# A decoder layer on eight cores: GpSimd splits a pair's value weights ahead of its output weights, and the rounded values get a second buffer

## The chip, the cores and the metric

One Trainium2 chip, eight cores, one program on all of them. Each core computes half of one sequence (256 of 512 tokens, four sequences) and needs nothing from the others. The metric is device time in microseconds of the slowest core, lower is better.

## The reference, cut to what matters

A decoder layer with post-norm: multi-head latent attention, cross attention over 64 context rows, and a mixture of experts with two shared ones, each added to its input and layer-normalised. The change lies in the first attention alone:

```python
q = rms_norm(x @ wq_a, q_a_norm_w) @ wq_b            # 16 heads of 128
ckv = x @ wkv_a
c, k_pe = ckv[..., :128], ckv[..., 128:]
kv = rms_norm(c, kv_a_norm_w) @ wkv_b                # per head: 64 for the keys, 128 values
k_nope, v = kv[..., :NOPE], kv[..., NOPE:]
scores = einsum('bhqd,bhkd->bhqk', qs, ks) * SCALE
attn = softmax(scores, axis=-1)
out = einsum('bhqk,bhkd->bhqd', attn, v)
return out.transpose(0, 2, 1, 3).reshape(b, t, H * VD) @ wo
```

## The kernel before

Every float32 operand of a matmul is split in two: `_hi` is the value rounded to the matmul's format (written by ScalarE as a copy), `_lo` is what the rounding left (a subtraction on VectorE or GpSimd). A product is three matmuls: hi by hi, hi by lo, lo by hi (`three`).

The attention phase goes head by head through 16 periods; two heads are a pair with common weights. In period n TensorE turns the probabilities of head n (line 458) and computes the scores of head n+1 in turns (441), then adds the output projection of head n-2 to `Y` (`output`, 493, six matmuls of 512 columns), makes the values of head n-1 (`values`, 483, three matmuls of 256 columns), projects queries or keys of a later pair (409, 421), and weighs the latents with the probabilities of head n (`weigh`, 472, twelve matmuls). The values are made from the weighed latents: `latent` in bank `M` goes to `ol_hi` (ScalarE, 728) and `ol_lo` (VectorE, 959); `values` multiplies them by the value weights into bank `TR[0]`; `keep_values` rounds them to `o_hi` (ScalarE, 734), `split_values` takes `o_lo` (VectorE, 964), and `output` multiplies them by the output weights. Each engine's program is written out by hand, in order; semaphores carry the dependences. VectorE's period is: `pT_lo` and the row maximum twice (954, 937), the probabilities (942, 949), `o_lo`, `ol_lo`; in some periods `less_means`, `add_up` and `take_means` (1022, 1026) centre the context keys `k_sel` and the cross attention's query weights in `stage`, in SBUF.

A pair's value and output weights are one tile `wvo`, 1280 columns: 256 of values (two heads of 128), then 1024 of output weights. SP loads it in two buffers in turn (`load_vo`). ScalarE rounds it in two halves of 640 columns (line 702): the first at the end of period 2j-1, the second in the middle of period 2j. GpSimd takes `wvo_lo` of all 1280 columns in one operation in period 2j (`split_vo`, 1128), which waits for both halves; `wvo_lo_kept` counts pairs. `values(2j)` comes in period 2j+1, for the last pair in period 15, and `output(2j)` a period later. Around it GpSimd's order is: `q_lo` of pair j+1 (250), `split_vo(j)`, `wqk_lo` of pair j+3 (1123), in the odd period the rotation of queries (238, 240, 245), then `xwq_lo` (1164) in periods 9, 11, 13 and 15, and in period 13 the wide value tiles `v_wide`, `vb_hi`, `vb_lo` (1170 to 1178).

`o_hi` and `o_lo` have one buffer, so `keep_values(n)` waits until `output(n-1)` is done (`y_done`, which counts tiles, two a head). Behind the last period TensorE's order is:

```python
turn_context_keys()
output(H - 2, (0,))
values(H - 1)
output(H - 2, (1,))
output(H - 1)
fill(LN_FILL)
```

Then VectorE and ScalarE normalise `Y`, GpSimd makes `kb_hi` and `kb_lo` (1184), TensorE turns the result (603), and the cross phase begins (line 1340).

Of the kernel before, what the change touches and what calls it, by code (L numbers as in the profile page):

```python
# [8 lines left out]
ACT = mybir.ActivationFunctionType  # L9
ALU = mybir.AluOpType  # L10
# [3 lines left out]
P = 128  # L14
B, T, D = 4, 512, 512
SHARES = CORES // B
NQ = T // SHARES
TT = T // P
QT = NQ // P
# [3 lines left out]
H, DK, ROPE, NOPE, VD = 16, 128, 64, 64, 128  # L23
# [8 lines left out]
VO_W = 2 * VD + 2 * D  # L32
# [52 lines left out]
def f32(ap):  # L85
    return ap.bitcast(F32)
# [26 lines left out]
def three(hi_lo_lhsT, hi_lo_rhs):  # L113

    (lh, ll), (rh, rl) = hi_lo_lhsT, hi_lo_rhs
    return [(lh, rh), (lh, rl), (ll, rh)]

def attention_phase(nc, kept, dram):
# [7 lines left out]
    with ExitStack() as ctx:  # L126
        m = Memory(nc, ctx)
# [40 lines left out]
        wvo_raw = m.sb("wvo_raw", [P, 2, VO_W])  # L168
        wvo_hi, wvo_lo = m.split("wvo", [P, 2, VO_W])
# [6 lines left out]
        probs = m.sb("probs", [P, QT, T])  # L176
        pT_hi, pT_lo = m.split("pT", [P, TT, NQ])
        ol_hi, ol_lo = m.split("ol", [P, NQ])
        o_hi, o_lo = m.split("o", [P, NQ])
        neg_max = m.sb("neg_max", [P, 2, QT])  # L180
        total = m.sb("total", [P, 2, QT])
        inv = m.sb("inv", [P, 2, QT])
# [29 lines left out]
        latent, value = M[:, 0:NQ], TR[0][:, 0:NQ]  # L212
# [42 lines left out]
        @block.sync  # L255
        def _(sp):
            def load_qk(j):

                if j >= 2:
                    sp.wait_ge(s["wqk_lo_kept"], j - 1)  # L260
                sp.dma_start(wqk_raw[:, j % 2, :], dram["wqk"][j]).then_inc(s[f"wqk_loaded{j % 2}"], 16)

            def load_vo(j):
                if j >= 2:
                    sp.wait_ge(s["wvo_lo_kept"], j - 1)
                sp.dma_start(wvo_raw[:, j % 2, :], dram["wvo"][j]).then_inc(s[f"wvo_loaded{j % 2}"], 16)

            def swap(j):

                sp.wait_ge(s["q_kept"], j)  # L270
                if j > 1:
                    sp.wait_ge(s["q_turned"], j)
                else:
                    sp.wait_ge(s["first_q"], 4)
                for e, r in ((0, NOPE), (1, 0)):
                    for a, b in ((r, r + HALF), (r + HALF, r)):
                        sp.dma_start(q_swap[a:a + HALF, e, :], q_raw[b:b + HALF, e, :]).then_inc(s["q_swapped"], 16)

            def load_x(u, tiles):
                sp.dma_start(x_in[:, tiles, :], dram["x"].rearrange("(t p) d -> p t d", p=P)[:, tiles, :])\  # L280
                  .then_inc(s[f"x_loaded{u}"], 16)

            def copy_rotated_keys():

                sp.wait_ge(s["abT_hi_kept"], 5)
                sp.wait_ge(s["abT_lo_kept"], 5)
                for part in (k_hi, k_lo):
                    for e, r in ((0, NOPE), (1, 0)):
                        sp.dma_start(f32(part[r:r + ROPE, 1, e, :]), f32(part[r:r + ROPE, 0, e, :])).then_inc(s["keys_copied"], 16)

            wa = dram["wa"].rearrange("(k p) n -> p k n", p=P)
            sp.dma_start(wa_raw[:, 0:DT // 2, :], wa[:, 0:DT // 2, :]).then_inc(s["wa_loaded"], 16)
            sp.dma_start(wa_raw[:, DT // 2:, :], wa[:, DT // 2:, :]).then_inc(s["wa_more_loaded"], 16)
            load_x(0, slice(0, 1))
            load_x(1, slice(1, 2))
            sp.wait_ge(s["rows_set"], 1)
            sp.dma_start(rows_raw[0:BIASES, :], dram["xrows"]).then_inc(s["x_loaded2"], 16)
            load_x(2, slice(2, TT))
            load_qk(0)
            sp.dma_start(norm_w[:, :], dram["norm_w"]).then_inc(s["small_loaded"], 16)  # L300
            load_qk(1)
            sp.dma_start(ktab[:, :, :, :], dram["rope_tok"]).then_inc(s["small_loaded"], 16)
            sp.dma_start(tab[:, :, :, :], dram["rope_T"]).then_inc(s["tab_loaded"], 16)
            for dst, name in ((ctx_in[:, :], "ctx"), (ln_wb[:, :, :], "xln_wb"),
                              (head_mask[:, :, :], "head_mask"), (vmask[:, :, :], "vmask")):
                sp.dma_start(dst, dram[name]).then_inc(s["context_loaded"], 16)
            load_vo(0)
            wkv = dram["xwkv"].rearrange("(k p) j n -> p k j n", p=P)
            sp.wait_ge(s["xT_done"], TT)
            sp.dma_start(xwkv, wkv[:, :, 0:2, :]).then_inc(s["stage_loaded"], 16)  # L310
            load_qk(2)
            load_qk(3)
            for g in range(2):
                sp.dma_start(v_in[g], wkv[:, :, 2 + g, :]).then_inc(s["v_loaded"], 16)
            load_vo(1)
            swap(1)
            copy_rotated_keys()
            for j in range(2, PAIRS):

                if j + 2 < PAIRS:  # L320
                    load_qk(j + 2)
                swap(j)
                load_vo(j)
                if j == 4:
                    sp.wait_ge(s["kv_done"], 1)
                    sp.dma_start(stage[:, :, :], dram["xwq"].rearrange("(k p) n -> p k n", p=P))\
                      .then_inc(s["stage_loaded"], 16)
            sp.wait_ge(s["xwq_lo_kept"], DT)
            sp.dma_start(stage[:, :, :], dram["xwo"].rearrange("(k p) n -> p k n", p=P)).then_inc(kept["xwo_loaded"], 16)

        @block.tensor
        def _(pe):
# [141 lines left out]

            def values(n):
                j, o = n // 2, n % 2 * VD
                pe.wait_ge(s["wvo_lo_kept"], j + 1)
                pe.wait_ge(s["ol_lo_kept"], n + 1)

                pe.wait_ge(s["pT_lo_kept"], min(QT * (n + 1) + 1, QT * H))  # L480
                for i, (lhsT, rhs) in enumerate(three((wvo_hi[:, j % 2, o:o + VD], wvo_lo[:, j % 2, o:o + VD]),
                                                      (ol_hi[:, :], ol_lo[:, :]))):
                    mm = pe.matmul(value, lhsT, rhs, start=i == 0, stop=i == 2)
                mm.then_inc(s["o_done"], 1)

            def output(n, tiles=tuple(range(QT))):
                j, o = n // 2, 2 * VD + n % 2 * D
                pe.wait_ge(s["o_lo_kept"], n + 1)
                for t in tiles:
                    for i, (lhsT, rhs) in enumerate(three(  # L490
                            (o_hi[:, t * P:(t + 1) * P], o_lo[:, t * P:(t + 1) * P]),
                            (wvo_hi[:, j % 2, o:o + D], wvo_lo[:, j % 2, o:o + D]))):
                        mm = pe.matmul(Y[t][:, :], lhsT, rhs, start=False, stop=n == H - 1 and i == 2)
                    mm.then_inc(s["y_done"], 1)
# [42 lines left out]
            def period(n):  # L537
                for t in range(QT):
                    turn(n, t)
                    if n + 1 < H:  # L540
                        scores(n + 1, t)
                    if n == t == 0:
                        k_project(1)
                if n == 1:
                    q_project(2)
                if n in KV_PERIODS:
                    project_ctx(KV_PERIODS.index(n))
                if n >= 2:
                    output(n - 2)
                if n:  # L550
                    values(n - 1)
                after_ctx(n)
                if n and n % 2 == 0 and n // 2 + 2 < PAIRS:
                    q_project(n // 2 + 2)
                if n > 1 and n % 2 == 1 and n // 2 + 2 < PAIRS:
                    k_project(n // 2 + 2)
                weigh(n)
                if n == 1:
                    k_project(2)
# [47 lines left out]
        def _(act):  # L607
# [121 lines left out]

            def keep_values(n):  # L730
                act.wait_ge(s["o_done"], n + 1)
                if n:
                    act.wait_ge(s["y_done"], QT * n)
                act.activation(o_hi[:, :], value, ACT.Copy).then_inc(s["o_hi_kept"], 1)

            def first_period():

# [128 lines left out]
        def _(dve):  # L866
# [94 lines left out]

            def split_values(n):
                dve.wait_ge(s["o_hi_kept"], n + 1)
                dve.tensor_tensor(o_lo[:, :], value, f32(o_hi[:, :]), ALU.subtract).then_inc(s["o_lo_kept"], 1)

            def period(n):
                split_turned(n, 0)
# [9 lines left out]
                if n and n < H - 1:  # L977
                    split_values(n - 1)
# [107 lines left out]
        def _(pool):  # L1086
# [37 lines left out]
                    .then_inc(s["wqk_lo_kept"], 1)  # L1124

            def split_vo(j):
                pool.wait_ge(s["wvo_hi_kept"], 2 * (j + 1))
                pool.tensor_tensor(wvo_lo[:, j % 2, :], wvo_raw[:, j % 2, :], f32(wvo_hi[:, j % 2, :]), ALU.subtract)\  # L1128
                    .then_inc(s["wvo_lo_kept"], 1)

            pool.memset(rows_raw[:, :], 0.0).then_inc(s["rows_set"], 1)
            pool.memset(q_first[:, 1, :], 0.0).then_inc(s["rows_set"], 1)
# [18 lines left out]
            for n in range(H):  # L1151
                j = n // 2
# [1024 lines left out]
```

## Time and profile before

| | |
|---|---|
| median of 3 runs | 272.31 us (271.79 to 273.34) |
| the profiled execution | 269.7 us |
| its slowest core's span | 267.9 us (the cores: 264.9 to 267.9) |
| PE busy | 245.1 us, 91% |
| DVE busy | 195.8 us, 73% |
| ACT busy | 161.3 us, 60% |
| POOL busy | 151.7 us, 57% |

PE is TensorE's matmuls, PEld its weight loads, DVE VectorE, ACT ScalarE, POOL GpSimd, SPq the queue that issues loads. The spans are from a core's first to its last instruction; the execution's time holds also what lies around them. The attention phase goes to about 160 us, cross attention to about 196 us, the experts to the end. The rows are those of core 6, the slowest, where no other core is named.

### The profile page before, as it was taken

The numbers are of one execution on the slowest core, as the hardware profiler recorded it, in microseconds if no ns is written. First come the engines' busy times: TensorE is split into PE (matmuls) and PEld (weight loads), VectorE is DVE, ScalarE is ACT, GpSimd is POOL, SyncE is SP. The second block draws the span as 40 slices with busy tenths as digits, with TensorE's granted clock in tenths as the row PEclk, the third lists the DMA queues.
The fourth block names the chain that finished last, engine by engine and source line by source line (L and its number), as shares of the span: only waits on it lengthen the run. The fifth ranks groups of instructions, "written<-read, shape, count | busy, mean of one in ns | idle before, by whom it ended". The sixth has DMA issues, their size and how long they took to land. (4 is left out here: it accounts for less than half of the span.)

```text
span 267.9 us, 4361 instructions; the slowest of 8 cores (264.9 to 267.9 us)
## 1 busy us (share of the span) xinstructions
PE 245.1 (91%) x1499; PEld 207.2 (77%) x1499; DVE 195.8 (73%) x389; ACT 161.3 (60%) x317; POOL 151.7 (57%) x123
## 2 busy tenths in 40 slices
PE   7898777999998999999999979889899999999991
PEld 7796555768686787878888758666679999999991
DVE  0568766667829989898999555796656998785744
ACT  3388676765855968777877542655675733533432
POOL 3046569349439195887678556047414699853320
PEclk9999797999999999999999999999999999999997
DMA  4999441123105430211200316800058367252002
GB/s 119 298 309 266 164 99 51 52 115 104 66 5 150 170 112 7 58 63 38 83 0 1 87 72 168 313 2 0 0 180 247 91 221 235 81 157 78 5 0 78
DMA packets 15634, 29.10 MB, mean 109 GB/s; under 512 B 2582, under 2 KB 5206, under 8 KB 15612
## 3 DMA queue, kind: packets, MB, share of 16 engines
q1 hardware_dynamic: 15532, 28.69, 34.4%
q8 instruction: 12, 0.20, 0.3%
q0 software_dynamic: 80, 0.13, 0.2%
q14 instruction: 10, 0.08, 0.1%
HBM read 26.85 MB, written 0.52 MB: 102 GB/s over the span
## 5 line engine op out<-in xcount | busy, mean ns | idle before, releaser
L1627 POOL TENSOR_TENSOR gu_lo<-gu_raw,gu_hi 128x512 fp32r<-128x512 f32 (+1 forms) x24 | 31.3, 1330 | 5.8 <-ACT gu_hi L1616 5.8
L1128 POOL TENSOR_TENSOR wvo_lo<-wvo_raw,wvo_hi 128x1280 fp32r<-128x1280 f32 x8 | 23.6, 2946 | 18.0 <-ACT wvo_hi L702 18.0
L713 ACT ACTIVATE X<-X,neg_max 128x512 f32<-128x512 f32 x32 | 21.1, 660 | 12.6 <-DVE neg_max L937 11.6
L1749 PE MATMUL GU<-xT_hi,gu_hi 128*128 128x256 f32 x112 | 28.2, 284 | 0.0
L1749 PE MATMUL GU<-xT_hi,gu_lo 128*128 128x256 f32 x112 | 28.0, 282 | 0.0
L954 DVE TENSOR_TENSOR pT_lo<-TR,pT_hi 128x512 fp32r<-128x512 f32 x32 | 21.9, 685 | 5.5 <-ACT pT_hi L720 5.2
L949 DVE TENSOR_SCALAR probs<-X,inv 128x512 f32<-128x512 f32 x32 | 24.0, 751 | 1.1
L937 DVE TENSOR_REDUCE neg_max<-X 128x1 f32<-128x512 f32 x32 | 21.8, 681 | 2.0 <-PE X L441 2.0
L458 PE MATMUL TR<-ident,probs 128*128 128x128 f32 x128 | 19.9, 279 | 2.4 <-DVE probs L949 1.2
L1749 PEld LDWEIGHTS GU<-xT_hi,gu_hi 128*128 128x128 f32 x112 | 21.4, 191 | 0.7 <-ACT xT_hi L93 0.4
L1749 PEld LDWEIGHTS GU<-xT_hi,gu_lo 128*128 128x128 f32 x112 | 21.4, 191 | 0.3
L2017 POOL TENSOR_TENSOR fh_lo<-h,fh_hi 128x256 fp32r<-128x256 f32 x12 | 9.8, 816 | 20.3 <-DVE fh_hi L1901 20.3
L720 ACT ACTIVATE pT_hi<-TR 128x512 fp32r<-128x512 f32 x32 | 18.5, 595 | 4.1 <-PE TR L458 3.8
L472 PE MATMUL M<-pT_hi,c_hi 128*128 128x256 f32 x64 | 18.9, 295 | 1.8 <-DVE pT_lo L954 1.8
L1844 ACT ACTIVATE silu<-GU,bias 128x256 f32<-128x256 f32 x16 | 7.5, 473 | 21.5 <-PE GU L1749 21.5
L1123 POOL TENSOR_TENSOR wqk_lo<-wqk_raw,wqk_hi 128x640 fp32r<-128x640 f32 x8 | 12.5, 1565 | 13.2 <-ACT wqk_hi L709 13.2
L458 PEld LDWEIGHTS TR<-ident,probs 128*128 128x128 f32 x128 | 15.5, 143 | 5.7 <-issue 1.9
L441 PE MATMUL X<-k_hi,q_hi 128*128 128x512 f32 x32 | 16.0, 501 | 2.6 <-DVE q_lo L897 1.7
L472 PE MATMUL M<-pT_hi,c_lo 128*128 128x256 f32 x64 | 18.1, 282 | 0.0
L472 PE MATMUL M<-pT_lo,c_hi 128*128 128x256 f32 x64 | 18.1, 282 | 0.0
L1749 PE MATMUL GU<-xT_lo,gu_hi 128*128 128x256 f32 x112 | 18.0, 283 | 0.0
L250 POOL TENSOR_TENSOR q_lo<-q_rot,q_hi 128x512 fp32r<-128x512 f32 x7 | 9.2, 1318 | 11.9 <-ACT q_hi L679 11.8
(388 smaller groups left out, 787.9 us busy)
## 6 DMA issues: line engine op xcount, KB each, us to landing
gu_raw<-in_wgu_dram SPq DMA_DIRECT2D x6, 1024.0 KB, 6.3
wvo_raw<-in_wvo_dram SPq DMA_DIRECT2D x8, 640.0 KB, 4.2
dn_raw<-in_wdn_dram SPq DMA_DIRECT2D x6, 512.0 KB, 6.2
wqk_raw<-in_wqk_dram SPq DMA_DIRECT2D x8, 320.0 KB, 7.1
stage<-in_xwkv_dram SPq DMA_DIRECT2D x1, 1024.0 KB, 10.3
stage<-in_xwq_dram SPq DMA_DIRECT2D x1, 1024.0 KB, 8.0
stage<-in_xwo_dram SPq DMA_DIRECT2D x1, 1024.0 KB, 5.1
gu_raw<-in_wsu_dram SPq DMA_DIRECT2D x2, 512.0 KB, 3.7
```

The costliest lines, as they stand in the source:

```text
L441: mm = pe.matmul(S[t][:, :], lhsT, rhs, start=i == 0, stop=i == 2)
L458: mm = pe.transpose(TR[t][:, k * P:(k + 1) * P], probs[:, t, k * P:(k + 1) * P], ident[:, :])
L472: mm = pe.matmul(latent, lhsT, rhs, start=k == 0 and i == 0, stop=k == TT - 1 and i == 2)
L713: act.activation(S[t][:, :], S[t][:, :], ACT.Exp, bias=neg_max[:, n % 2, t:t + 1], scale=1.0, accum_out=total[:, n % 2, t:t + 1]).then_inc ...
L720: act.activation(pT_hi[:, :, t * P:(t + 1) * P], TR[t][:, :].rearrange("p (k q) -> p k q", k=TT), ACT.Copy).then_inc(s["pT_hi_kept"], 1)
L937: dve.tensor_reduce(neg_max[:, n % 2, t:t + 1], S[t][:, :], AX.X, ALU.max, negate=True)\
L949: dve.tensor_scalar(probs[:, t, :], S[t][:, :], inv[:, n % 2, t:t + 1], None, ALU.mult)\
L954: dve.tensor_tensor(pT_lo[:, :, t * P:(t + 1) * P], TR[t][:, :].rearrange("p (k q) -> p k q", k=TT), f32(pT_hi[:, :, t * P:(t + 1) * P]), ...
L1123: pool.tensor_tensor(wqk_lo[:, j % 2, :], wqk_raw[:, j % 2, :], f32(wqk_hi[:, j % 2, :]), ALU.subtract)\
L1128: pool.tensor_tensor(wvo_lo[:, j % 2, :], wvo_raw[:, j % 2, :], f32(wvo_hi[:, j % 2, :]), ALU.subtract)\
L1627: op = pool.tensor_tensor(gu_lo[:, k % 2, d, 0:width(k)], gu_raw[:, k % 2, d, 0:width(k)], f32(gu_hi[:, k % 2, d, 0:width(k)]), ALU.subtract)
L1749: mm = pe.matmul(GU[k % 2 * HT + a][:, u * NQ:(u + 1) * NQ], lhsT, rhs, start=i == 0, stop=i == len(steps) - 1)
```

## The change

`split_vo` on GpSimd takes a pair's `wvo_lo` in two operations: the 256 value columns as soon as ScalarE has rounded the first half, then the 1024 output columns when it has rounded the second. `wvo_lo_kept` now counts two a pair: `values` waits for the first of them, `output` for the second (a new wait), and `load_vo` for both. `o_hi` and `o_lo` get two buffers, used by heads in turn, and `keep_values(n)` waits for `output(n-2)` instead of `output(n-1)`. Nothing else changes, neither the arithmetic nor any engine's order.

```diff
@@ -176,7 +176,7 @@
         probs = m.sb("probs", [P, QT, T])
         pT_hi, pT_lo = m.split("pT", [P, TT, NQ])
         ol_hi, ol_lo = m.split("ol", [P, NQ])
-        o_hi, o_lo = m.split("o", [P, NQ])
+        o_hi, o_lo = m.split("o", [P, 2, NQ])
         neg_max = m.sb("neg_max", [P, 2, QT])
         total = m.sb("total", [P, 2, QT])
         inv = m.sb("inv", [P, 2, QT])
@@ -262,7 +262,7 @@
 
             def load_vo(j):
                 if j >= 2:
-                    sp.wait_ge(s["wvo_lo_kept"], j - 1)
+                    sp.wait_ge(s["wvo_lo_kept"], 2 * (j - 1))
                 sp.dma_start(wvo_raw[:, j % 2, :], dram["wvo"][j]).then_inc(s[f"wvo_loaded{j % 2}"], 16)
 
             def swap(j):
@@ -474,7 +474,7 @@
 
             def values(n):
                 j, o = n // 2, n % 2 * VD
-                pe.wait_ge(s["wvo_lo_kept"], j + 1)
+                pe.wait_ge(s["wvo_lo_kept"], 2 * j + 1)
                 pe.wait_ge(s["ol_lo_kept"], n + 1)
 
                 pe.wait_ge(s["pT_lo_kept"], min(QT * (n + 1) + 1, QT * H))
@@ -485,10 +485,11 @@
 
             def output(n, tiles=tuple(range(QT))):
                 j, o = n // 2, 2 * VD + n % 2 * D
+                pe.wait_ge(s["wvo_lo_kept"], 2 * j + 2)
                 pe.wait_ge(s["o_lo_kept"], n + 1)
                 for t in tiles:
                     for i, (lhsT, rhs) in enumerate(three(
-                            (o_hi[:, t * P:(t + 1) * P], o_lo[:, t * P:(t + 1) * P]),
+                            (o_hi[:, n % 2, t * P:(t + 1) * P], o_lo[:, n % 2, t * P:(t + 1) * P]),
                             (wvo_hi[:, j % 2, o:o + D], wvo_lo[:, j % 2, o:o + D]))):
                         mm = pe.matmul(Y[t][:, :], lhsT, rhs, start=False, stop=n == H - 1 and i == 2)
                     mm.then_inc(s["y_done"], 1)
@@ -729,9 +730,9 @@
 
             def keep_values(n):
                 act.wait_ge(s["o_done"], n + 1)
-                if n:
-                    act.wait_ge(s["y_done"], QT * n)
-                act.activation(o_hi[:, :], value, ACT.Copy).then_inc(s["o_hi_kept"], 1)
+                if n > 1:
+                    act.wait_ge(s["y_done"], QT * (n - 1))
+                act.activation(o_hi[:, n % 2, :], value, ACT.Copy).then_inc(s["o_hi_kept"], 1)
 
             def first_period():
 
@@ -961,7 +962,7 @@
 
             def split_values(n):
                 dve.wait_ge(s["o_hi_kept"], n + 1)
-                dve.tensor_tensor(o_lo[:, :], value, f32(o_hi[:, :]), ALU.subtract).then_inc(s["o_lo_kept"], 1)
+                dve.tensor_tensor(o_lo[:, n % 2, :], value, f32(o_hi[:, n % 2, :]), ALU.subtract).then_inc(s["o_lo_kept"], 1)
 
             def period(n):
                 split_turned(n, 0)
@@ -1124,9 +1125,10 @@
                     .then_inc(s["wqk_lo_kept"], 1)
 
             def split_vo(j):
-                pool.wait_ge(s["wvo_hi_kept"], 2 * (j + 1))
-                pool.tensor_tensor(wvo_lo[:, j % 2, :], wvo_raw[:, j % 2, :], f32(wvo_hi[:, j % 2, :]), ALU.subtract)\
-                    .then_inc(s["wvo_lo_kept"], 1)
+                for i, cols in enumerate((slice(0, 2 * VD), slice(2 * VD, VO_W))):
+                    pool.wait_ge(s["wvo_hi_kept"], 2 * j + i + 1)
+                    pool.tensor_tensor(wvo_lo[:, j % 2, cols], wvo_raw[:, j % 2, cols], f32(wvo_hi[:, j % 2, cols]),
+                                       ALU.subtract).then_inc(s["wvo_lo_kept"], 1)
 
             pool.memset(rows_raw[:, :], 0.0).then_inc(s["rows_set"], 1)
             pool.memset(q_first[:, 1, :], 0.0).then_inc(s["rows_set"], 1)
```

## Rows read from the trace of the kernel before

**Rows 1.** All cores: span, mean granted clock of TensorE.

```profile
core 6: 267.9 us, clock 0.981
core 7: 264.9 us, clock 0.995
```

**Rows 2.** Windows, core 6: length, busy us (instructions), PEclk (granted clock), DMA, GB/s.

```profile
40.00:45.00 5.00, 2.93 (x13) 2.25 (x12) 3.66 (x8) 3.40 (x7) 5.00 (x4) 0.75 0.24 69
60.00:100.00 40.00, 38.91 (x220) 31.02 (x219) 30.75 (x60) 26.66 (x57) 25.22 (x15) 1.00 0.31 97
196.00:256.00 60.00, 60.00 (x429) 55.84 (x429) 47.29 (x75) 30.55 (x39) 34.64 (x33) 1.00 0.46 144
```

**Rows 3.** Timeline, GpSimd, period 2: start, length, operation, [idle before, releaser].

```profile
60.62 2.95 POOL L1128 TENSOR_TENSOR wvo_lo<-wvo_raw,wvo_hi 128x1280 fp32r<-128x1280 f32 x1 [3.50 <-ACT wvo_hi L702]
63.52 1.58 POOL L1123 TENSOR_TENSOR wqk_lo<-wqk_raw,wqk_hi 128x640 fp32r<-128x640 f32 x1
```

**Rows 4.** Timeline, end of period 4 and period 5.

```profile
81.11 1.57 POOL L1123 TENSOR_TENSOR wqk_lo<-wqk_raw,wqk_hi 128x640 fp32r<-128x640 f32 x1
...
81.46 1.77 DVE L1026 SCALAR_TENSOR_TENSOR k_sel<-mean,k_sel 128x512 f32<-128x512 f32 x1
...
82.64 1.72 POOL L238 TENSOR_TENSOR q_cos<-q_raw,tab 128x512 f32<-128x512 f32 x1
...
83.98 0.36 PE L483 MATMUL TR<-ol_hi,wvo_hi 128*128 128x256 f32 x1 [0.55 <-DVE pT_lo L954]
```

**Rows 5.** Timeline, period 9.

```profile
116.46 1.30 POOL L1164 TENSOR_TENSOR xwq_lo<-stage,xwq_hi 128x512 fp32r<-128x512 f32 x1
...
116.79 1.52 DVE L1026 SCALAR_TENSOR_TENSOR stage<-mean,stage 128x512 f32<-128x512 f32 x1
...
119.06 0.36 PE L483 MATMUL TR<-ol_hi,wvo_hi 128*128 128x256 f32 x1 [0.33 <-DVE pT_lo L954]
```

**Rows 6.** Timeline, VectorE's line 1026 in period 7, GpSimd beside it in period 13.

```profile
103.54 0.69 DVE L1026 SCALAR_TENSOR_TENSOR stage<-mean,stage 128x512 f32<-128x512 f32 x1
...
139.64 2.40 POOL L1170 TENSOR_TENSOR v_wide<-v_sel,vmask 128x1024 f32<-128x1024 f32 x1
...
141.85 0.74 DVE L1026 SCALAR_TENSOR_TENSOR stage<-mean,stage 128x512 f32<-128x512 f32 x1
...
142.11 1.38 POOL L1176 CAST vb_hi<-v_wide 128x1024 fp32r<-128x1024 f32 x1
```

**Rows 7.** Timeline, period 15.

```profile
146.69 2.93 POOL L1128 TENSOR_TENSOR wvo_lo<-wvo_raw,wvo_hi 128x1280 fp32r<-128x1280 f32 x1 [0.70 <-ACT wvo_hi L702]
...
147.14 0.42 PEld L458 LDWEIGHTS TR<-ident,probs 128*128 128x128 f32 x4 [0.37 <-DVE probs L949]
...
149.58 1.29 POOL L1164 TENSOR_TENSOR xwq_lo<-stage,xwq_hi 128x512 fp32r<-128x512 f32 x1
...
149.67 0.39 PE L483 MATMUL TR<-ol_hi,wvo_hi 128*128 128x256 f32 x1 [0.50 <-POOL wvo_lo L1128]
...
150.59 0.83 DVE L983 TENSOR_TENSOR k_sel<-k_sel,k_var 128x512 f32<-128x512 f32 x1
...
151.66 0.46 PE L528 MATMUL QK<-ident,k_sel 64*128 64x64 f32 x4
```

**Rows 8.** Timeline, end of attention, start of the cross phase.

```profile
153.18 0.29 PE L483 MATMUL TR<-ol_hi,wvo_lo 128*128 128x256 f32 x1
...
153.53 0.39 PE L493 MATMUL Y<-wvo_lo,o_hi 128*128 128x512 f32 x1
...
153.75 0.39 PE L493 MATMUL Y<-wvo_hi,o_lo 128*128 128x512 f32 x1
154.24 0.38 ACT L734 ACTIVATE o_hi<-TR 128x256 fp32r<-128x256 f32 x1 [2.00 <-PE Y L493]
...
155.13 0.50 PE L493 MATMUL Y<-wvo_hi,o_hi 128*128 128x512 f32 x1 [0.99 <-DVE o_lo L964]
...
160.32 1.16 PE L1340 MATMUL xQ<-xwq_hi 128*128 128x512 f32 x4 [0.33 <-PEq L126]
```

## The prediction

> **What bounds the kernel now.** I read the cores first, then the windows by stage, then the list of waits, and last the timelines around each wait that the change touches. The profiled execution took 269.7 us; its slowest core spans 267.9 us, and 1.8 us lie around the span. The median of the runs shown is 272.31 us, so the sum is made on the profile and taken off 272.31. Core 6 is 3.0 us longer than core 7 at a lower mean clock [rows 1]; from 40 to 45 us its mean granted clock was 0.75, so TensorE ran for half of that at 1.2 GHz instead of 2.4 [rows 2]. That lies ahead of nearly all that the change touches. From 60 to 100 us, in the attention periods, PE is busy 38.91 of 40 us, and from 196 to 256 us, in the experts, 60.00 of 60 [rows 2]. So TensorE sets the pace, its last 60 us can't shrink, and only its idle time ahead of them counts. In the attention such idle time is named for `values`, which waits for VectorE's `pT_lo` in periods 5 and 9 [rows 4, 5] and for GpSimd's `wvo_lo` in period 15 [rows 7], and for `output(15)`, which waits for `o_lo` [rows 8]. For every such wait I ask what released it, and what is late next.
>
> **Cost of the split itself.** Starts of back-to-back GpSimd operations lie 2.90 us apart behind 1280 columns [rows 3] and 1.53 behind 640 [rows 4]: 2.14 ns a column and 0.16 us fixed. Eight more operations are 8 x 0.16 = 1.3 us of GpSimd. In seven of the eight pairs this engine stands idle until ScalarE has rounded the second half, 3.50 us in pair 1 [rows 3] and still 0.70 in pair 7 [rows 7]; the 256 value columns (0.16 + 0.55 = 0.71 us by the line above), whose half is rounded a period earlier, go into or ahead of that idle time and cost nothing. Only in pair 0 does GpSimd come when both halves are ready; its 0.16 us delay a `wqk_lo` that is used a period later. Without the cover the price would be 0.16 us a pair. The 1024 columns left behind the release take 2.40 us (`v_wide`, the same size [rows 6]) where 1280 took 2.95 [rows 3], so **everything that GpSimd does behind a split comes 0.55 us earlier**.
>
> **Waits and the second buffer.** `output` gets one more wait on PE, 16 in all, with its own matmuls and the next `values` queued behind it. In the last pair even the whole tile is there at 146.69 + 2.93 = 149.62, 2 us ahead of line 528 (151.66 [rows 7]), behind which `output(14)` comes. No row prices a satisfied wait alone. From 60 to 100 us all idle time of PE is 1.09 us [rows 2], 0.55 of it named [rows 4]; the other 0.54 is spread over some five periods with a dozen waits each, so at most 0.01 us a wait. I take 0; the bounds are 0 and 0.15 for all 16 (a wait can't speed its own engine up). ScalarE loses one wait. The second buffer does nothing in periods 1 to 15: PE issues `output(n-2)` ahead of `values(n-1)`, so `y_done` is there when `o_done` comes. SP's `load_vo` waits for the same event under a new count, and its loads and the swaps behind it move with it, with periods in hand.
>
> **End of attention.** PE issues `values(15)`, three matmuls of `output(14)` on tile 1, then `output(15)`. `values(15)` ends at 153.18 + 0.29 = 153.47, yet `o_hi` starts at 154.24, after 2.00 us of idle that the matmuls of line 493 ended [rows 8]. Without that wait it starts a hand-over behind 153.47 (0.05 us, as from 149.62 to 149.67 [rows 7]), at 153.52: 0.72 us earlier. `o_lo` and `output(15)`, which idled 0.99 us, follow; PE's own work would allow 0.99 + 0.17 (in line 493 the next matmul starts 0.22 us behind one that is listed with 0.39 [rows 8]), so the chain of roundings decides: **0.72 us**. The statistics, GpSimd's masks and the next stage at 160.32 [rows 8] hang on this chain; I find no load and no engine that holds them back.
>
> **Period 15.** `values(14)` waits for the whole `wvo_lo` and idles 0.50 us [rows 7], with the same overlap 0.67. Split, that wait is gone. Next late is `k_sel` on VectorE: it ends at 150.59 + 0.83 = 151.42, and the turning of the context keys (line 528, 151.66) needs it [rows 7]. If `k_sel` stays where it is, 151.66 - 151.47 = 0.19 us are gained.
>
> **What the moved GpSimd work meets.** Line 1026 and `k_sel`'s line 983 are VectorE operations that read two tensors in SBUF. Line 1026 takes 0.69 us at 103.54, with GpSimd idle, and 0.74 at 141.85 [rows 6], but 1.77 at 81.46 [rows 4] and 1.52 at 116.79 [rows 5]. In each of the three later cases it ends 0.55 us behind the end of the GpSimd operation that was running when it came: 82.68 and 83.23; 117.76 and 118.31; 142.04 and 142.59. `k_sel` too: 150.87 and 151.42 [rows 7]. It waits for that operation to finish. I carry this pattern to the moved times:
> - Pair 2: `wqk_lo` [rows 4] ends at 82.13 instead of 82.68, so VectorE is 0.55 us earlier, and so is `pT_lo` behind it, for which `values` idled 0.55 us (0.72 with the overlap). Gain between 0 and 0.72; I take **0.55**.
> - Pair 4: `xwq_lo` [rows 5] ends at 117.21, still behind VectorE's arrival at 116.79. `values` idled 0.33 + 0.17 = 0.50: gain between 0 and 0.50, I take **0.50**.
> - Pair 6: `v_wide` now ends at 141.49, ahead of the arrival at 141.85, and the cast to `vb_hi` is in flight from 141.56 [rows 6]. Its own length: `q_cos` ended 1.13 us behind the VectorE operation [rows 4] where 512 columns take 1.29 [rows 7], 0.16 less than its length; `vb_hi` ended 0.90 behind, so it is 1.06 long and ends at 142.62. VectorE then ends at 143.17 instead of 142.59: **0.58 lost**, or nothing if a one-input cast doesn't block it. VectorE has no gap from there to the probabilities for which PE idles already in period 15 (0.37 us on the weight side [rows 7]), so PE loses 0.58 there.
>
> The Trainium skill, Advanced Engine Details and Errata, GPSIMD Details, says that GpSimd shares a read and a write interface with VectorE and conflicts with its instructions that have two SBUF inputs. The trace agrees (1.77 against 0.69 us), and by that sentence the cast is no exception: 270.5 with it, 270.2 without.
>
> That loss meets period 15's gain of 0.67, and `values(14)` comes 0.09 us earlier. `k_sel` takes 0.69, clear of GpSimd's `xwq_lo`, and ends between 151.28 (its start not delayed) and 151.86 (delayed by all of 0.58); halfway, 151.57, PE goes on at 151.62, **0.04** earlier. Without the loss it is 151.33, 0.33 earlier.
>
> **Sum.** 0.55 + 0.50 + 0.04 + 0.72 = 1.81 us: 269.7 becomes 267.9 in the profile, and 272.31 becomes **270.5**.
>
> **Rivals.**
> - *The cast doesn't block.* 0.55 + 0.50 + 0.33 + 0.72 = 2.10: 270.2. For it: one input. Against: `vb_hi` at 1.38 us was itself stretched beside line 1026.
> - *The collisions don't move as reckoned*, VectorE meets an operation that ends as late. Then only the buffer and period 15 count: 0.72 + 0.19 = 0.91, 271.4. For it: in pair 4 arrival and new end are only 0.42 us apart. Against: in pair 2 it is 0.67, and line 1026's pattern holds to 0.01 us.
> - *The change doesn't do what it says*: another wait holds `o_hi` and `values(14)`, and 0.2 is left: 272.1. Against: the trace names line 493 and `wvo_lo`.
> - *Slower: one more stretch at 1.2 GHz on the slowest core.* Place: the first periods, where core 6 fell to 0.75 [rows 2]. Price: the 3.0 us between core 6 and core 7 [rows 1]; 272.31 - 1.81 + 3.0 = 273.5. It decides once it costs over 1.81 + 1.36. Against: nothing on PE changes ahead of 42 us, and from 60 us on the clock is 1.00 [rows 2].
>
> **Chances.** Forecast 0.47, cast free 0.15, collisions unmoved 0.22, no effect 0.07, slower 0.09. 0.5% of 272.31 is 1.36 us, about what a measurement of this kernel can tell from no change. Of the first two, 0.54 lie beyond it and 0.08 within by the spread of the runs; with the next two "same" is 0.37. The range goes from 2.10 and a spread of 0.7 below it (269.5) to the case without effect and its spread (272.6); the slower case is left out.
>
> **What would show it.** Right: `wvo_lo` twice in each pair, of 0.7 and 2.40 us; line 1026 at 1.2 us in pair 2, 1.0 in pair 4 and 1.3 in pair 6; no idle of PE on `wvo_lo`; `o_hi` of head 15 right behind line 483; a next stage that starts 1.8 us earlier on a core of equal clock. Wrong: line 1026 unchanged, or 0.74 in pair 6; `o_hi` still waiting for line 493; a lower clock behind 42 us.

## The result and the profile after

The changed kernel takes 270.69 us (median of 20 runs), the kernel before, run beside it, 272.34 (20 runs). The forecast was 270.5 us in 269.5 to 272.6. The ratio is 0.9947 with a 95% interval of 0.993 to 0.9963, 1.0 to 1.9 us faster; it compares the fast executions alone (its middle is 1.44 us), while the medians of all lie 1.65 us apart.

The profiled execution hides the gain. It took 270.14 us, against 269.7 before. Cores view, the lines that answer to [rows 1]:

```profile
core 0: 268.4 us, clock 0.970
...
core 5: 266.0 us, clock 0.980
...
core 7: 266.7 us, clock 0.974
```

The fastest core of before had 264.9 us at 0.995. Windows of core 5 (columns as in [rows 2]):

```profile
60.00:100.00 40.00, 39.45 (x223) 31.58 (x222) 32.55 (x64) 28.28 (x61) 25.20 (x19) 1.00 0.32 102
196.00:256.00 60.00, 60.00 (x403) 56.21 (x402) 43.87 (x70) 27.57 (x35) 35.46 (x34) 0.92 0.39 124
```

From 60 to 100 us PE is busy 39.45 us where it had 38.91; the idle time fell from 1.09 to 0.55. From 196 to 256 us the granted clock was 0.92 where it had 1.00, and 403 matmuls fit in where there were 429. That is 0.90 to 0.95 on all eight cores of this execution. The same kernel profiled once more (`changed_again`, below) shows 1.00 there, so this belongs to the execution and not to the change. The comparison has to be made ahead of 196 us, by distances between landmarks, on cores whose clock is 1.00 in between.

Timeline of core 5, GpSimd, pair 1, the lines that answer to [rows 3]:

```profile
54.12 0.74 POOL L1130 TENSOR_TENSOR wvo_lo<-wvo_raw,wvo_hi 128x256 fp32r<-128x256 f32 x1
57.66 2.40 POOL L1130 TENSOR_TENSOR wvo_lo<-wvo_raw,wvo_hi 128x1024 fp32r<-128x1024 f32 x1 [2.80 <-ACT wvo_hi L703]
60.01 1.56 POOL L1124 TENSOR_TENSOR wqk_lo<-wqk_raw,wqk_hi 128x640 fp32r<-128x640 f32 x1
```

The value columns lie ahead of the idle time that ends with ScalarE's second half, and 2.40 us instead of 2.95 lie behind it. Core 5, pairs 2 and 4, timelines of GpSimd, VectorE and PE in turn (to [rows 4, 5]):

```profile
77.60 1.57 POOL L1124 TENSOR_TENSOR wqk_lo<-wqk_raw,wqk_hi 128x640 fp32r<-128x640 f32 x1
79.12 1.75 POOL L238 TENSOR_TENSOR q_cos<-q_raw,tab 128x512 f32<-128x512 f32 x1
...
78.50 1.22 DVE L1027 SCALAR_TENSOR_TENSOR k_sel<-mean,k_sel 128x512 f32<-128x512 f32 x1
...
80.47 0.36 PE L483 MATMUL TR<-ol_hi,wvo_hi 128*128 128x256 f32 x1
...
112.39 1.28 POOL L1166 TENSOR_TENSOR xwq_lo<-stage,xwq_hi 128x512 fp32r<-128x512 f32 x1
...
113.27 0.94 DVE L1027 SCALAR_TENSOR_TENSOR stage<-mean,stage 128x512 f32<-128x512 f32 x1
```

Line 1027 (line 1026 of before) takes 1.22 instead of 1.77 and 0.94 instead of 1.52. Both times it still ends 0.55 and 0.54 us behind GpSimd's operation (79.17 and 79.72; 113.67 and 114.21), and the 0.55 us of idle ahead of PE's line 483 are gone, as are the 0.33 us in pair 4 (line 483 starts there at 115.06 with no idle time in front). Core 5, pair 6 and period 15 (to [rows 6, 7]):

```profile
134.99 2.40 POOL L1172 TENSOR_TENSOR v_wide<-v_sel,vmask 128x1024 f32<-128x1024 f32 x1
137.46 1.04 POOL L1178 CAST vb_hi<-v_wide 128x1024 fp32r<-128x1024 f32 x1
138.57 2.74 POOL L1180 TENSOR_TENSOR vb_lo<-v_wide,vb_hi 128x1024 fp32r<-128x1024 f32 x1
...
142.95 2.39 POOL L1130 TENSOR_TENSOR wvo_lo<-wvo_raw,wvo_hi 128x1024 fp32r<-128x1024 f32 x1 [0.94 <-ACT wvo_hi L703]
...
137.78 1.26 DVE L1027 SCALAR_TENSOR_TENSOR stage<-mean,stage 128x512 f32<-128x512 f32 x1
...
146.98 0.69 DVE L984 TENSOR_TENSOR k_sel<-k_sel,k_var 128x512 f32<-128x512 f32 x1
...
147.82 0.43 PE L529 MATMUL QK<-ident,k_sel 64*128 64x64 f32 x4 [0.31 <-DVE k_sel L984]
```

The cast `vb_hi`, with one input, holds VectorE as well: it ends at 138.50 and line 1027 at 139.04. No engine waits for `wvo_lo` any more; PE waits for `k_sel`. Core 5, end of attention (to [rows 8]), timelines of PE and ScalarE:

```profile
149.21 0.28 PE L483 MATMUL TR<-ol_hi,wvo_lo 128*128 128x256 f32 x1
...
149.53 0.39 ACT L735 ACTIVATE o_hi<-TR 128x256 fp32r<-128x256 f32 x1 [1.51 <-PE TR L483]
...
150.52 0.47 PE L494 MATMUL Y<-wvo_hi,o_hi 128*128 128x512 f32 x1 [0.32 <-DVE o_lo L965]
...
155.67 1.17 PE L1342 MATMUL xQ<-xwq_hi 128*128 128x512 f32 x4 [0.33 <-PEq L126]
```

`o_hi` starts 0.04 us behind line 483's last matmul, where it started 0.77 behind.

Distances between starts, core 6 of before by [rows 4 to 8], core 5 of after by the rows above (100.04 is line 1027 of pair 3):

| from, to | before | after | gain | forecast |
|---|---|---|---|---|
| line 1026/1027: pair 2 to pair 3 | 22.08 | 21.54 | 0.54 | 0.55 |
| pair 3 to pair 4 | 13.25 | 13.23 | 0.02 | 0 |
| pair 4 to pair 6 | 25.06 | 24.51 | 0.55 | 0.50 |
| pair 6 to line 528/529 | 9.81 | 10.04 | -0.23 | 0.04 |
| line 528/529 to the next stage | 8.66 | 7.85 | 0.81 | 0.72 |
| sum | 78.86 | 77.17 | 1.69 | 1.81 |

1.69 us in the trace, 1.65 between the medians. The eight cores of a run agree: the whole distance is 78.84 to 78.92 us before and 77.17 to 77.23 after.

### The profile page after: what moved, and what is told of

It reads as the page before. It is cut to its first block and busy times, and to the rows that moved or that the text cites. A ratio compares the mean times of both kernels' runs of the same rounds, so it can differ in the third digit from the quotient of the medians.

```text
span 268.4 us, 4385 instructions; the slowest of 8 cores (266.0 to 268.4 us)
## 1 busy us (share of the span) xinstructions
PE 247.0 (92%) x1499; PEld 209.4 (78%) x1499; DVE 194.3 (72%) x389; ACT 161.3 (60%) x317; POOL 152.6 (57%) x131
## 5 line engine op out<-in xcount | busy, mean ns | idle before, releaser
L1130 POOL TENSOR_TENSOR wvo_lo<-wvo_raw,wvo_hi 128x256 fp32r<-128x256 f32 (+1 forms) x16 | 25.0, 1563 | 13.8 <-ACT wvo_hi L703 13.8
L1751 PE MATMUL GU<-xT_hi,gu_hi 128*128 128x256 f32 x112 | 28.9, 290 | 0.0
L1751 PE MATMUL GU<-xT_hi,gu_lo 128*128 128x256 f32 x112 | 28.7, 288 | 0.0
L1751 PEld LDWEIGHTS GU<-xT_hi,gu_hi 128*128 128x128 f32 x112 | 22.2, 198 | 0.7 <-ACT xT_hi L93 0.4
L1751 PEld LDWEIGHTS GU<-xT_hi,gu_lo 128*128 128x128 f32 x112 | 22.2, 198 | 0.3
```

The lines of the kernel that those rows point to most:

```text
L1130: pool.tensor_tensor(wvo_lo[:, j % 2, cols], wvo_raw[:, j % 2, cols], f32(wvo_hi[:, j % 2, cols]), ALU.subtract).then_inc(s["wvo_lo_kept"], 1)
L1751: mm = pe.matmul(GU[k % 2 * HT + a][:, u * NQ:(u + 1) * NQ], lhsT, rhs, start=i == 0, stop=i == len(steps) - 1)
```

## Experiments

Core 7 of before, at clock 1.00 throughout this stretch, has 78.88 us from line 1026 of pair 2 to the next stage; each kernel below is read on a core that is as undisturbed in this stretch. The last segment is that from pair 6's line 1026/1027 to the next stage: 18.49 before, 17.89 after. Ratios are against the kernel before on the same chip.

### The two parts by themselves, and the early piece held back

`buffer_only` is the kernel before with two buffers:

```diff
-        o_hi, o_lo = m.split("o", [P, NQ])
+        o_hi, o_lo = m.split("o", [P, 2, NQ])
...
-                if n:
-                    act.wait_ge(s["y_done"], QT * n)
-                act.activation(o_hi[:, :], value, ACT.Copy).then_inc(s["o_hi_kept"], 1)
+                if n > 1:
+                    act.wait_ge(s["y_done"], QT * (n - 1))
+                act.activation(o_hi[:, n % 2, :], value, ACT.Copy).then_inc(s["o_hi_kept"], 1)
```

The same index stands where `o_hi` and `o_lo` are read and `o_lo` is written; `split_only` below takes it out again in all these places.

> The kernel before with the second buffer of the rounded values alone; wvo_lo stays one operation. If only the end of attention needs the buffer: o_hi of head 15 starts behind values(15) instead of behind output(14), output(15) 0.72 us earlier, nothing before it moves (line 1026 stays at 1.77, 1.52 and 0.74 us, values(14) still idles 0.50 us on wvo_lo), 0.7 us under the kernel before (ratio 0.997). If the buffer is the whole change and the split gives nothing: 1.4 to 1.8 us under it (0.995 or less).

Ratio 0.9962 (0.9939 to 0.9985). Timeline, core 0, VectorE, ScalarE and PE:

```profile
78.96 1.78 DVE L1026 SCALAR_TENSOR_TENSOR k_sel<-mean,k_sel 128x512 f32<-128x512 f32 x1
...
151.00 0.38 ACT L734 ACTIVATE o_hi<-TR 128x256 fp32r<-128x256 f32 x1 [1.25 <-PE TR L483]
...
157.11 1.17 PE L1340 MATMUL xQ<-xwq_hi 128*128 128x512 f32 x4 [0.35 <-PEq L126]
```

From pair 2 to the next stage 78.15, 0.73 us less than before, all of it in the last segment (17.77 for 18.49). The second buffer gives the forecast's 0.72 at the end of attention and nothing ahead of it.

`split_only` is the changed kernel with one buffer for `o`:

```diff
-                if n > 1:
-                    act.wait_ge(s["y_done"], QT * (n - 1))
-                act.activation(o_hi[:, n % 2, :], value, ACT.Copy).then_inc(s["o_hi_kept"], 1)
+                if n:
+                    act.wait_ge(s["y_done"], QT * n)
+                act.activation(o_hi[:, :], value, ACT.Copy).then_inc(s["o_hi_kept"], 1)
```

> The change without the second buffer: wvo_lo in two operations, one buffer of rounded values. If the head start of GpSimd moves what VectorE collides with: the centring operation takes 1.22, 0.95 and 1.26 us in pairs 2, 4 and 6, PE gains 0.55 and 0.50 us in periods 5 and 9, some 0.04 in period 15, and o_hi of head 15 idles 2.0 us as before: 1.1 us under the kernel before (ratio 0.996). If the collisions count for nothing, only the wait of values(14) is gained: 0.2 us (0.999).

Ratio 0.9969 (0.9947 to 0.9992). Line 1027 takes 1.21, 0.93 and 1.29; in core 0 it starts at 78.87 in pair 2 and the next stage at 156.84, 77.97 us: 0.91 less than before. `o_hi` waits for line 494 again (2.27 us of idle). 0.73 + 0.91 = 1.64: the parts add up to the whole (1.69) within 0.1. The 1.1 us expected were 0.2 too much, as in the forecast's term for period 15: the last segment is 18.73, 0.24 longer than before.

`held` is the changed kernel, but the first piece waits for both halves of `wvo_hi`:

```diff
-                    pool.wait_ge(s["wvo_hi_kept"], 2 * j + i + 1)
+                    pool.wait_ge(s["wvo_hi_kept"], 2 * (j + 1))
```

> The changed kernel, but GpSimd's first operation on wvo_lo waits for both halves, as the one operation of before did: two operations, two buffers, no head start. If the gain of the split is the head start: GpSimd's work behind a split comes 0.16 us later than before instead of 0.55 earlier, the centring operation takes some 1.9, 1.7 and 0.9 us, and of the change 0.72 of the buffer and 0.2 of values(14) remain, less 0.3 to 0.5: 0.4 to 0.6 us under the kernel before (ratio 0.998). If it is the split and its finer count of events that gain: as the changed kernel, 1.4 to 1.8 us under it.

Ratio 0.9992 (0.9974 to 1.001). Timelines of GpSimd and VectorE, core 2:

```profile
75.91 3.08 POOL L1130 TENSOR_TENSOR wvo_lo<-wvo_raw,wvo_hi 128x256 fp32r<-128x256 f32 x2 [5.20 <-ACT wvo_hi L703]
78.94 1.58 POOL L1124 TENSOR_TENSOR wqk_lo<-wqk_raw,wqk_hi 128x640 fp32r<-128x640 f32 x1
...
79.17 1.90 DVE L1027 SCALAR_TENSOR_TENSOR k_sel<-mean,k_sel 128x512 f32<-128x512 f32 x1
```

Two pieces in a row take 3.08 us instead of 2.95, and line 1027 grows by the same 0.13, from 1.77 to 1.90. The distances are 22.22 from pair 2 to 3 and 14.21 from pair 4 to 5, each 0.13 to 0.14 over before (22.09, 14.07). So the second operation costs GpSimd 0.13 us once the cover is gone, and PE loses it in the two pairs where VectorE meets a delayed operation; what pays is that one piece goes ahead of the wait. The second buffer's 0.73 remains, less 0.27: 0.46 us in all by the distances (78.42). The times can't tell that from nothing, since the interval of the ratio holds both. Of the 0.2 us expected from `values(14)` nothing came: its wait for `wvo_lo` is gone, but `xwq_lo` now ends at 149.03, and `k_sel`, 0.55 us behind it, holds PE. VectorE and PE, core 2:

```profile
148.65 0.93 DVE L984 TENSOR_TENSOR k_sel<-k_sel,k_var 128x512 f32<-128x512 f32 x1
...
149.72 0.43 PE L529 MATMUL QK<-ident,k_sel 64*128 64x64 f32 x4 [0.55 <-DVE k_sel L984]
```

`changed_again` is the changed kernel on this chip.

> The changed kernel again, for the sum and for the clock. By the trace its next stage starts 1.8 us earlier than before; if nothing gives it back, 1.8 us under the kernel before (ratio 0.9934), and parts and whole agree: buffer 0.7 and split 1.1. If the lower granted clock of its first profile in the experts (0.81) belongs to the change, this profile shows it again and the gain is 1.0 us or less (0.996 or more).

Ratio 0.9938 (0.9915 to 0.9962), and 77.19 us from pair 2 to the next stage, as in the first profile. Windows of core 0:

```profile
196.00:256.00 60.00, 60.00 (x423) 55.71 (x422) 44.34 (x70) 28.66 (x38) 36.07 (x34) 1.00 0.47 134
```

The clock is 1.00 here on all eight cores.

### Does VectorE wait for what GpSimd has in flight?

`wide_first` puts the three wide value tiles ahead of `xwq_lo` in period 13, so that `vb_lo` and not `vb_hi` is in flight when line 1027 comes. Only the order of the two blocks in GpSimd's loop is changed:

```diff
-                c, odd = divmod(n - XWQ_PERIOD - 2, 2)
-                if 0 <= c < DT and odd:
...
                 if n == H - 3:
...
+                c, odd = divmod(n - XWQ_PERIOD - 2, 2)
+                if 0 <= c < DT and odd:
```

> The changed kernel with GpSimd's wide value tiles in front of its xwq_lo in period 13: the same operations, so that vb_lo (2.42 us) instead of vb_hi (1.04) is in flight when the centring operation of pair 6 comes. If that operation waits for the one in flight: it takes 2.5 us instead of 1.26, and VectorE and then PE lose 1.2 us more: 0.3 to 0.6 us under the kernel before (ratio 0.998 to 0.999). If only the cast blocks, or the operation waits a fixed time: 1.3 us or 0.7, and 1.65 us or more under the kernel before (0.994).

Ratio 1.0003 (0.999 to 1.0017). Timelines of GpSimd and VectorE, core 4:

```profile
137.10 2.42 POOL L1175 TENSOR_TENSOR vb_lo<-v_wide,vb_hi 128x1024 fp32r<-128x1024 f32 x1
...
137.55 2.52 DVE L1027 SCALAR_TENSOR_TENSOR stage<-mean,stage 128x512 f32<-128x512 f32 x1
```

2.52 us for an operation that takes 0.68 alone, ending at 140.07, again 0.55 behind GpSimd's end at 139.52. So it waits for the operation in flight, and no fixed time. The last segment is 19.15, 1.26 more than after, three quarters of the 1.69 us that the change won. The distances leave 0.46 us under the kernel before, within the 0.3 to 0.6 expected; the ratio of the times doesn't show them.

`early_means` takes line 1027 of pair 2, with the sum in front of it (line 1023), one period ahead, to a time when GpSimd is idle:

```diff
-                if n == KV_PERIOD + 3:
+                if n == KV_PERIOD + 2:
                     dve.wait_ge(s["kv_kept"], 1)
                     less_means(heads_of(k_sel[:, :]), mean[:, 0:XH], s["centred"], 2)
```

> The changed kernel with the centring of k_sel on VectorE at the end of period 3 instead of 4: GpSimd idles there, and TensorE has the context projection ahead of what it needs from VectorE. If the collision of pair 2 costs what is left of it: that operation takes 0.69 us instead of 1.22, values(3) no longer waits, and PE gains 0.3 to 0.5 us in periods 4 and 5: 2.0 to 2.1 us under the kernel before (ratio 0.992). If VectorE has slack there: 1.65 us under it, as the changed kernel (0.994).

Ratio 0.9893 (0.9874 to 0.9912). Line 1027 takes 0.69, and the next stage starts at 154.69 (core 4), 0.98 ahead of the changed kernel's 155.67, both counted from cores whose `ol_lo` starts at 66.68 and 66.69 ahead of the new place and at 77.38 and 77.39 ahead of the old one. That is more than the stretching's 0.53 (1.22 - 0.69) and twice the 0.3 to 0.5 expected. A window from 80 to 92 us has PE busy for 11.95 of 12 us with 78 matmuls, and in the changed kernel for 11.46 with 71: half of the gain is idle time, the rest lies in matmuls that follow each other more closely. The moved pair occupied VectorE for 1.9 us (0.67 + 1.22); at its old place the softmax's operations were queued behind it, and at the new one they fall where `pT_lo` used to wait 0.55 us for ScalarE and PE has the context projection in hand. That this accounts for the second half of the gain is argued and not shown.

### A move that collides elsewhere

`early_wide` takes the wide tiles from period 13 to period 5, to leave pair 6's line 1027 clear:

```diff
-                if n == H - 3:
+                if n == KV_PERIOD + 4:
```

> The changed kernel with GpSimd's wide value tiles (v_wide, vb_hi, vb_lo) made in period 5 instead of 13, where the engine idles 4.4 us. If the cast to vb_hi is what the centring operation waits for in pair 6: that operation takes 0.69 us instead of 1.26, and from its start to the next stage it is 17.4 to 17.6 us instead of 17.94; with the changed kernel's 1.65 this makes 2.1 us under the kernel before (ratio 0.992). q_lo of pair 4 comes 1.5 us later and is read two periods later, which costs nothing. If period 15 is held by ScalarE's chain to k_sel whatever VectorE does: 17.9 us as in the changed kernel, 1.65 us under the kernel before (0.994).

Ratio 1.011 (1.0087 to 1.0134): 3 us slower than before, 4.7 us later than the changed kernel at the next stage (160.37). Pair 6 came out as expected, 0.68 us and a last segment of 17.43. The loss lies in the stretch from pair 2 to 3, 26.47 us instead of 21.54. Core 4, timelines of GpSimd, VectorE and PE:

```profile
85.88 1.04 POOL L1178 CAST vb_hi<-v_wide 128x1024 fp32r<-128x1024 f32 x1
87.00 2.35 POOL L1180 TENSOR_TENSOR vb_lo<-v_wide,vb_hi 128x1024 fp32r<-128x1024 f32 x1
...
86.06 0.94 DVE L1000 TENSOR_SCALAR xqb_hi<-ident,q_bias 128x128 fp32r<-128x128 f32 x1
87.03 2.40 DVE L1003 TENSOR_SCALAR xqb_lo<-xqb_hi,q_bias 128x128 fp32r<-128x128 f32 x1
89.36 0.68 DVE L955 TENSOR_TENSOR pT_lo<-TR,pT_hi 128x512 fp32r<-128x512 f32 x1
...
90.18 0.35 PE L483 MATMUL TR<-ol_hi,wvo_hi 128*128 128x256 f32 x1 [2.91 <-DVE pT_lo L955]
```

`xqb_hi` and `xqb_lo`, 0.29 and 0.28 us in the changed kernel, ran into `vb_hi` and `vb_lo`. `pT_lo` stood behind them, and PE idled 2.91 us. Windows of the same core right behind that (the granted clock is the third number from the end):

```profile
90.00:92.00 2.00, 1.82 (x9) 1.41 (x10) 1.97 (x6) 1.19 (x4) 1.28 (x2) 0.76 0.03 8
92.00:94.00 2.00, 2.00 (x7) 1.55 (x8) 1.84 (x4) 1.73 (x4) 0.65 (x1) 0.50 0.00 0
94.00:96.00 2.00, 2.00 (x12) 2.00 (x10) 0.00 (x0) 0.14 (x1) 2.00 (x2) 0.50 0.08 24
96.00:97.00 1.00, 1.00 (x7) 1.00 (x6) 0.10 (x1) 0.47 (x1) 1.00 (x1) 0.50 0.22 60
97.00:98.00 1.00, 1.00 (x4) 0.81 (x4) 1.00 (x3) 0.60 (x1) 1.00 (x2) 0.56 0.61 94
98.00:99.00 1.00, 1.00 (x8) 0.84 (x7) 1.00 (x2) 0.26 (x1) 1.00 (x2) 1.00 0.55 184
```

Some 0.8 us after PE had work again the clock fell to 0.50, 1.2 GHz, stayed there for 6.8 us by these windows and came back to 2.4. The other cores show it too: from 90 to 100 us the mean is 0.66 on seven cores and 0.83 on one. This is the mechanism of the slower rival, met in another place and by another cause.

`wide_bias_last` is `early_wide` with these operations of the query bias (lines 998 to 1003) moved from period 5 to a place behind period 15, where VectorE waits anyway:

```diff
-                if n == XWQ_PERIOD - 1:
-                    dve.wait_ge(s["context_loaded"], 64)
-                    dve.tensor_scalar(q_bias[:, :], ln_wb[:, 1, 0:1], X_SCALE, None, ALU.mult).then_inc(s["small_made"], 1)
...
             for n in range(H):
                 period(n)
+            dve.wait_ge(s["context_loaded"], 64)
+            dve.tensor_scalar(q_bias[:, :], ln_wb[:, 1, 0:1], X_SCALE, None, ALU.mult).then_inc(s["small_made"], 1)
...
             split_values(H - 1)
```

> As early_wide, with VectorE's three small operations for the query bias (L998, L1000, L1003: q_bias, xqb_hi, xqb_lo) moved from the end of period 5 to a place behind period 15, ahead of the last split_values. In early_wide xqb_lo, which has two inputs in SBUF, started at 87.03, when GpSimd's vb_lo had just begun, and took 2.40 us where it takes 0.29 in the changed kernel; xqb_hi took 0.94 for 0.29. The 2.8 us stand in front of pT_lo, TensorE waits 2.9 us for that, and its clock is then 0.60 and 0.71 between 90 and 100 us. Theory 1 (this collision and the clock behind it are the whole loss of early_wide): the stretch from pair 2's mean to pair 3's goes from 26.5 back to 21.5 us, the clock there stays 1.00, and the kernel is 0.5 us faster than the changed one: ratio to the kernel before 0.992 to 0.994. Theory 2 (GpSimd is late for the latents and weights of the next pair because of the 5.8 us of wide tiles): the stretch stays over 24 us and the ratio near 1.01.

Ratio 0.9934 (0.9908 to 0.996). On core 6 line 1018, the moved 1027, starts at 78.68 and 100.20, 21.52 us apart; the next stage is at 155.38, 76.70 us behind pair 2 where the changed kernel has 77.17. Theory 1 holds: the meeting and the clock behind it were the whole loss, and the clock is 1.00 from 90 to 100 us on all cores. What either of the two cost by itself no run separates. The late `q_lo` (89.57 here, 87.86 in the changed kernel) costs nothing.

### Both moves

`both_early` has the moves of `early_means` and `early_wide` together.

> Both moves on the changed kernel: wide tiles in period 5, centring of k_sel at the end of period 3. Only pair 4's collision (0.95 us) is left. If the two gains add up: 2.4 to 2.6 us under the kernel before (ratio 0.991). If one hides the other: 2.1 us or less (0.992 or more).

Ratio 0.9906 (0.9888 to 0.9923), no better than `early_means` alone. Here the bias's operations came 1.1 us earlier and were stretched to 0.65 and 1.07 us; the stretch from pair 2's line 1027 to pair 3's is 31.91 us against 31.23, and the last segment 17.43.

`both_bias_last` is that with the bias moved too.

> As both_early, with the query bias's operations behind period 15. In both_early xqb_hi took 0.65 and xqb_lo 1.07 (0.28 and 0.29 without GpSimd beside them), and the stretch from pair 2's mean to pair 3's was 31.91 us against 31.23 in early_means. Theory 1 (the 1.16 us of stretching are that 0.68): 31.2 us or a little less, next stage at 154.0 to 154.5 on an undisturbed core where early_means has 154.69, ratio to the kernel before 0.987 to 0.9885, the fastest of all. Theory 2 (the late q_lo, 89.12 for 86.84, costs the 0.68): the stretch stays at 31.9 and the ratio at 0.9906.

Ratio 0.9891 (0.9861 to 0.9921). VectorE and PE, core 2:

```profile
67.92 0.69 DVE L1018 SCALAR_TENSOR_TENSOR k_sel<-mean,k_sel 128x512 f32<-128x512 f32 x1
...
99.14 0.68 DVE L1018 SCALAR_TENSOR_TENSOR stage<-mean,stage 128x512 f32<-128x512 f32 x1
...
136.90 0.68 DVE L1018 SCALAR_TENSOR_TENSOR stage<-mean,stage 128x512 f32<-128x512 f32 x1
...
154.33 0.93 PE L1340 MATMUL xQ<-xwq_hi 128*128 128x512 f32 x3 [0.33 <-PEq L126]
```

31.22 us from pair 2 to 3 again, last segment 17.43, and the earliest start of the next stage of all kernels, 154.33.

`means_bias_last` and `early_means_again` are `early_means` with the bias moved, and unchanged.

> As early_means, with the query bias's operations behind period 15, where VectorE stands idle for 1.4 us. Nothing of GpSimd lies beside them in early_means (0.29 each), so only their own 0.75 us leave period 5. Theory 1 (VectorE is short there, since TensorE's waits between 84 and 88 us are only 0.05 us but its matmuls come less densely): up to 0.5 us faster than early_means, 31.23 going to 30.8. Theory 2 (they lie in VectorE's slack): the same as early_means, 31.2, ratio 0.9893. In both the last stretch must not grow by more than 0.1.

> The kernel early_means once more, on the same chip as the three with the bias moved. Theory 1 (its 1.8 us of VectorE work leave the stretch in which VectorE is behind, and the gain over the changed kernel is nearly twice the collision's 0.53): next stage again 0.9 to 1.1 us earlier than in the changed kernel's trace (155.67), ratio 0.988 to 0.990. Theory 2 (the second half of its gain was a chance of one profile): 0.991 to 0.992.

Ratios 0.9909 (0.9885 to 0.9934) and 0.9914 (0.9886 to 0.9941). The next stage starts at 154.77 (core 6) and 154.67 (core 7), the stretch is 31.22 in both. The bias's 0.75 us alone lay in VectorE's slack (theory 2 of the first), and the 1.0 us that `early_means` gains in the trace came back (theory 1 of the second), though the time ratio in this batch was 0.2% above the range expected. `both_bias_last` has the lowest ratio of its batch, 0.9891, but the intervals of the three overlap; that it is the best rests on the traces, 86.41 us from line 1018 of pair 2 to the next stage against 86.90 in `early_means`.

## Why the prediction was right, and where it missed

- **TensorE sets the pace, and its idle time ahead of the experts is what counts**: held. The segments sum to 1.69 us, the medians differ by 1.65. That 1.81 was so near is in part luck: period 15 was put 0.27 too high, three other segments 0.16 too low.
- **Cost of the split**: held. 0.74 and 2.40 us, the first one hidden; `held` shows the price without the cover, 0.13 us, where 0.16 was reckoned.
- **Pairs 2 and 4**: 0.54 and 0.55 for 0.55 and 0.50. The forecast had called 0.50 the most that pair 4 could give; the matmuls behind the vanished wait also follow more closely (0.35 us from line 483's first to line 409's first, where it was 0.43). VectorE's line ended 0.55 us behind GpSimd's operation in flight in every case, up to 2.52 us long in `wide_first`.
- **Pair 6**: the cast blocks. 1.26 us for the 1.3 forecast, and its own length 1.04 for 1.06. The sentence of the Trainium skill (Advanced Engine Details and Errata, GPSIMD Details) that GpSimd and VectorE conflict where VectorE's instruction has two SBUF inputs agrees with this: line 1027, which reads `mean` and the tile it writes, both in SBUF, takes 0.68 us alone and 1.26 beside the cast.
- **Period 15: the step that missed.** The forecast put `k_sel` "halfway" between not delayed and delayed by all of 0.58, and came to 0.04 us earlier; the trace has it 0.23 later. By the rows: `k_sel` starts 9.20 us behind line 1027 instead of 8.74, so 0.46 of the 0.52 us that line 1027 gained in length arrive. They come by way of the probabilities: `probs` (line 949/950), ScalarE's table load behind `pT_hi` and `k_var` all start 0.46 later behind line 1027 too (4.95, 7.27 and 8.57 us for 4.49, 6.81 and 8.11). Against the forecast's 9.03 for `k_sel` that is 0.17; `k_sel` is 0.14 shorter, as forecast; and PE starts 0.15 us behind its end, not 0.05, which is the other 0.10. The mechanism was named rightly, the term was mis-sized by 0.27. `both_bias_last` confirms it from the other side: with line 1027 at 0.68 us, `k_sel` starts 8.74 us behind it again (136.90 and 145.64), and PE 0.15 behind its end; so without the delay the gain is 9.81 - 9.58 = 0.23, where the forecast had 0.33 for that case.
- **End of attention**: 0.81 for 0.72. The wait itself gave 0.77 - 0.04 = 0.73; line 483 ended 0.14 nearer to line 529; the roundings behind took 0.10 more, and 0.04 came from the stretch behind them.
- **Rivals**: that the cast doesn't block, that the meetings don't move and that nothing happens are each refuted by the rows above. The slower rival didn't come either: from 60 to 196 us the clock is 1.00 on all cores of both kernels, and ahead of 60 us its mean falls below 1.00 on three cores before (0.91 to 0.94) and on four after (0.94 to 0.97). `early_wide` shows such a stretch in mid-attention, behind 2.9 us of idle PE that a moved GpSimd operation caused.

## What to carry to other kernels

An engine off the critical path is to be asked at every move which operation of its neighbour it will be beside: here the same rule won 1.1 us in pairs 2 and 4, cost 0.5 in pair 6 (a last segment of 17.89 where 17.43 was possible), and in one experiment lost 4.7. A VectorE operation that reads two tensors in SBUF is best placed where GpSimd is idle, however small it is, since what it is held up by is the rest of GpSimd's operation and not its own length. Where a delay meets a chain of the same engine without gaps, carry all of it to the end rather than half: here 0.46 of 0.52 us arrived.

## What the runs showed of the hardware that had not been expected

- VectorE's operations that read one tensor and one column in SBUF were held up as well: `xqb_lo` (`xqb_hi` and the column `q_bias`), 128 x 128, took 2.40 us for 0.28 beside `vb_lo`, and `xqb_hi` (`ident` and `q_bias`) 0.94 for 0.29 beside the cast `vb_hi`. Both ended 0.08 us behind GpSimd's operation; the 128 x 512 line 1027 ended 0.54 to 0.55 behind. What in these two operations makes them wait stays open.
- The clock fell from 1.00 to 0.50 behind 2.91 us of idle PE in a stage that had run at 1.00 in every other kernel here, and stayed there for 6.8 us although PE was busy.
- In one execution all eight cores had a granted clock of 0.81, neither of the two levels, for stretches between 204 and 245 us with PE busy 4.00 of 4 us; windows of core 7, changed kernel:

```profile
200.00:204.00 4.00, 4.00 (x34) 4.00 (x35) 3.66 (x8) 3.29 (x3) 2.66 (x3) 1.00 0.96 318
...
208.00:212.00 4.00, 4.00 (x28) 3.83 (x27) 3.93 (x7) 1.98 (x2) 3.29 (x4) 0.81 0.76 212
...
244.00:248.00 4.00, 4.00 (x26) 3.57 (x25) 2.81 (x5) 2.27 (x3) 2.83 (x4) 1.00 0.00 0
```

What set it off stays open; no run here was made for it.
